# Softmax denominators by TensorE transposes and VectorE sums, in other steps, and a reordered prologue

**Trace summary.** How to read it: one execution, slowest core, us unless ns; L and a number is a source line. 1 busy time by engine, 2 the same in 40 slices (tenths; PEclk the granted TensorE clock), 3 DMA queues, 4 the chain that set the end, 5 groups by cost and what they waited for, 6 DMA issues and landing times. The chain is left out here.

```text
span 307.6 us, 4591 instructions; the slowest of 8 cores (306.1 to 307.6 us)
## 1 busy us (share of the span) xinstructions
PE 292.1 (95%) x1741; PEld 254.6 (83%) x1741; DVE 259.3 (84%) x403; ACT 192.7 (63%) x253; POOL 35.1 (11%) x60
## 2 busy tenths in 40 slices
PE   6969999999999999999999999999999999989991
PEld 5858887888888888888888888888888998969891
DVE  4597899879987998799879987998789669979795
ACT  2467977586768676867676757674767655414560
POOL 3571200020002000200020002000200000211122
PEclk9999999999999999999999999999999999999996
DMA  6850200200020002000200010000000000000011
GB/s 164 206 109 2 69 2 1 68 2 0 0 70 0 0 2 69 0 2 0 68 4 0 0 36 0 1 2 0 0 2 0 2 0 2 1 1 2 0 36 34
DMA packets 10022, 7.38 MB, mean 24 GB/s; under 512 B 3856, under 2 KB 9488, under 8 KB 10000
## 3 DMA queue, kind: packets, MB, share of 16 engines
q1 hardware_dynamic: 9728, 7.09, 8.7%
q10 hardware_dynamic: 272, 0.00, 0.0%
HBM read 6.56 MB, written 0.52 MB: 23 GB/s over the span
## 5 line engine op out<-in xcount | busy, mean ns | idle before, releaser
L398 ACT ACTIVATE p<-ps_s 128x1024 f32<-128x1024 f32 x64 | 65.8, 1028 | 63.1 <-PE ps_s L925 63.0
L555 DVE TENSOR_TENSOR p_lo<-p,p_hi 128x1024 fp32r<-128x1024 f32 x64 | 77.7, 1216 | 24.5 <-ACT p_hi L399 24.1
L399 ACT ACTIVATE p_hi<-ps_s 128x1024 fp32r<-128x1024 f32 x64 | 65.7, 1026 | 0.0
L940 PE MATMUL ps_out<-p_hi,v_lo 128*128 128x512 f32 (+1 forms) x144 | 55.2, 384 | 0.5 <-DVE p_lo L555 0.5
L940 PE MATMUL ps_out<-p_lo,v_hi 128*128 128x512 f32 (+1 forms) x144 | 53.6, 372 | 0.0
L925 PE MATMUL ps_s<-qT_hi,kT_lo 128*128 128x512 f32 (+1 forms) x144 | 53.3, 370 | 0.0
L940 PE MATMUL ps_out<-p_hi,v_hi 128*128 128x512 f32 (+1 forms) x144 | 53.3, 370 | 0.0
L925 PE MATMUL ps_s<-qT_hi,kT_hi 128*128 128x512 f32 (+1 forms) x144 | 53.1, 368 | 0.0
L925 PE MATMUL ps_s<-qT_lo,kT_hi 128*128 128x512 f32 (+1 forms) x144 | 53.1, 368 | 0.0
L566 DVE TENSOR_TENSOR sum_a<-sum_a,p 128x1024 f32<-128x1024 f32 x28 | 34.1, 1218 | 0.0
L925 PEld LDWEIGHTS ps_s<-qT_lo,kT_hi 128*128 128x128 f32 x144 | 27.2, 189 | 5.0
(11 more groups left out here) (163 smaller groups left out, 547.5 us busy)
## 6 DMA issues: line engine op xcount, KB each, us to landing
wq_raw<-in_L_attn_Wq_dram SPq DMA_DIRECT2D x8, 256.0 KB, 3.6
wo_raw<-in_L_attn_Wout_dram SPq DMA_DIRECT2D x8, 256.0 KB, 2.8
x_own<-in_L_attn_x_dram SPq DMA_DIRECT2D x2, 256.0 KB, 3.5
x_other<-in_L_attn_x_dram SPq DMA_DIRECT2D x2, 256.0 KB, 4.2
out_dram<-y SPq DMA_DIRECT2D x4, 128.0 KB, 1.7
wkv_raw<-in_L_attn_Wkv_dram SPq DMA_DIRECT2D x1, 256.0 KB, 5.9
wi_gate<-in_L_ffn_w_gate_dram SPq DMA_DIRECT2D x1, 256.0 KB, 5.5
wi_up<-in_L_ffn_w_up_dram SPq DMA_DIRECT2D x1, 256.0 KB, 6.3
```

The source lines that it names most:

```text
L398: act.activation(p32[n % NB][:, :], ps_s[n % 2][:, :], ACT.Exp, scale=SCALE)
L399: act.activation(p_hi[n % NB][:, :], ps_s[n % 2][:, :], ACT.Exp, scale=SCALE).then_inc(p_hi_done, 1)
L555: nc.vector.tensor_tensor(p_lo[n % NB][:, :], p32[n % NB][:, :], p_hi[n % NB][:, :], ALU.subtract).then_inc(p_lo_done, 1)
L940: ins = pe.matmul(ps_out[:, q], v[a][:, t, :], (p_hi, p_lo)[w][n % NB][:, j * (W // per):(j + 1) * (W // per)], start=(t == 0 and m == 0), ...
```

**Timings so far.**

| what | value |
|---|---|
| time, median of 3 | 309.66 us (309.31 to 310.47) |
| the profiled execution: time, span | 309.4 us, 307.6 us |
| the cores' spans | 306.1 to 307.6 us |
| granted TensorE clock, mean per core | 0.992 to 0.997 |
| busy in the span: TensorE, VectorE, ScalarE, GpSimd | 95%, 84%, 63%, 11% |
| 45 to 240 us: TensorE, VectorE, ScalarE busy | 194.73, 171.50, 134.43 of 195 us |
| 0 to 25 us: TensorE, VectorE, ScalarE busy | 19.88, 16.29, 11.15 of 25 us |

**Task.**

```python
def _L0_attn_ref(x, g_norm, Wq, Wkv, Wout, g_out):      # 16 heads of 128, one shared k and v
    xn = _layernorm(x, g_norm)
    q, kv = xn @ Wq, xn @ Wkv
    k, v = kv[..., :DIM_HEAD], kv[..., DIM_HEAD:]
    ...                                                  # q and k are L2-normalised and scaled
    attn = softmax(einsum('bhid,bjd->bhij', q, k))
    out = einsum('bhij,bjd->bhid', attn, v)
    return _layernorm(out.reshape(B, N, HEADS * DIM_HEAD) @ Wout, g_out)

x = _layernorm(x + _L0_attn_ref(x, ...))                 # x is (4, 1024, 256), float32
x = _layernorm(x + _L0_ffn_ref(x, ...))                  # gate, up, down with int8 weights, 256 -> 1024 -> 256
```

**Change tried.** The column of ones goes. TensorE now transposes each 128 x 128 tile of `p_sum` into `ps_aux` (512 columns of it for a full head in place of 8), and VectorE sums each transposed tile along its free axis before it takes the reciprocal. The even head's denominators are queued in step 3 in place of step 5, ahead of q's transposes in step 4, which now wait for VectorE's sum; the wait for q's low part moves to step 6. VectorE's split of the next q weights moves from step 0 to step 5 of a pair. In the prologue ScalarE's high half of the second q weights moves behind the other rows' evacuation, and VectorE takes each group's normalisation ahead of a sum of q's squares.

```diff
-    AT_Q, AT_DEN_ODD, AT_Y_ODD, AT_QT, AT_DEN_EVEN, AT_Y_EVEN = 0, 1, 2, 4, 5, 6
+    AT_Q, AT_DEN_ODD, AT_Y_ODD, AT_DEN_EVEN, AT_QT, AT_Y_EVEN = 0, 1, 2, 3, 4, 6
...
-        ones = sb("ones", [P, 2], F32)
...
+        den = sb("den", [P, 2, HT], F32)
...
-            return ps_aux[:, start:start + 2 * len(tiles(e))].rearrange("p (t n) -> p t n", n=2)
+            return ps_aux[:, start:start + P * len(tiles(e))].rearrange("p (t n) -> p t n", n=P)
...
# ScalarE, prologue
             x_evac(1)
-            wq_split(1)
             q_evac(0, ps_s[1])
             kv_evac(0, ps_out)
             x_evac(2)
             qt_evac(0, 0, ps_s[0][:, 0:OWN])
             x_evac(3)
+            wq_split(1)
...
# VectorE
             def den_inverse(e):
                 dve.wait_ge(den_mm, e + 1)
                 ts = tiles(e)
-                nc.vector.reciprocal(rden[:, e % 2, ts.start:ts.stop], den_ps(e)[:, :, 0]).then_inc(den_inv, 1)
+                nc.vector.tensor_reduce(den[:, e % 2, ts.start:ts.stop], den_ps(e), AX.X, ALU.add).then_inc(den_sum, 1)
+                dve.wait_ge(den_sum, e + 1)
+                nc.vector.reciprocal(rden[:, e % 2, ts.start:ts.stop], den[:, e % 2, ts.start:ts.stop]).then_inc(den_inv, 1)
...
-            for hd in range(2):
-                q_norm_sum(0, hd)
-            for g in range(2, NT // PT):
-                x_apply(g)
+            x_apply(2)
+            q_norm_sum(0, 0)
+            x_apply(3)
+            q_norm_sum(0, 1)
...
                     if s == 0:
                         sum_unit(2 * k, 2)
-                        if k + 2 < PAIRS:
-                            wq_split(k + 2)
...
                     if s == UH + 1:
                         sum_unit(2 * k + 1, 3)
                         sum_fold(2 * k + 1)
+                        if k + 2 < PAIRS:
+                            wq_split(k + 2)
...
# TensorE
                 pe.wait_ge(p_summed, e + 1)
                 for i in range(len(tiles(e))):
-                    ins = pe.matmul(den_ps(e)[:, i], p_sum[e % 2][:, i * P:(i + 1) * P], ones[:, :], start=True, stop=True)
+                    ins = pe.transpose(den_ps(e)[:, i], p_sum[e % 2][:, i * P:(i + 1) * P], ident[:, :])
...
-                    if s == AT_QT:
+                    if s == AT_DEN_EVEN:
                         if k >= 1:
                             pe.wait_ge(y_added, 2 * k)
+                        else:
+                            pe.wait_ge(q_copied, k + 2)
+                        denominators(2 * k)
+                    if s == AT_QT:
+                        pe.wait_ge(den_sum, 2 * k + 1)
                         for hd in range(2):
                             q_transpose(k + 1, hd, ps_aux[:, hd * OWN:(hd + 1) * OWN])
-                    if s == AT_DEN_EVEN:
+                    if s == AT_Y_EVEN:
                         pe.wait_ge(qt_lo, 2 * k + 4)
-                        denominators(2 * k)
-                    if s == AT_Y_EVEN:
                         project(2 * k)
```

More of the change, by code:

```diff
@@ L156, in bass_mqa_postln_swiglu_core @@
         a_done, p_summed = map(sem, ("a_done", "p_summed"))
-        den_mm, den_inv, ot_hi, ot_lo, y_mm, y_added = map(
-            sem, ("den_mm", "den_inv", "ot_hi", "ot_lo", "y_mm", "y_added"))
+        den_mm, den_sum, den_inv, ot_hi, ot_lo, y_mm, y_added = map(
+            sem, ("den_mm", "den_sum", "den_inv", "ot_hi", "ot_lo", "y_mm", "y_added"))
         post_step, post_mv, post_eps, post_rstd, x2_done = map(
@@ L167, in bass_mqa_postln_swiglu_core @@
         y_stats = [sem(f"y_stats{t}") for t in range(HT)]
-        CONSTS, F_DMAS, F_CASTS = 7, 6, 6
+        CONSTS, F_DMAS, F_CASTS = 6, 6, 6
         AT_START, AT_X, AT_KEYS, AT_NORM, AT_TURN = 11, (2, 4), 2, 8, 2
@@ L277, in _ @@
             nc.gpsimd.memset(ident[:, :], 0.0).then_inc(const_ready, 1)
-            nc.gpsimd.memset(ones[:, :], 1.0).then_inc(const_ready, 1)
             nc.gpsimd.memset(half_neg[:, :], -0.5).then_inc(const_ready, 1)
```

**Outcome.** The edit saved 1.4% of the run time.

The changed kernel takes 306.24 us (median of 4, 305.76 to 307.35) against 310.07 us (309.31 to 311.41) of the kernel before beside it. The ratio on record is 0.9863, with a 95% interval of 0.9817 to 0.991; the two medians alone give 0.988. Ratios, and the medians of the experiments, are of fast runs alone: executions in which the cores of one die ran longer at a lower granted clock are left out. In the profiled execution the slowest core's span goes from 307.6 to 304.4 us.

The account below looks back on a forecast made before the run. TensorE was taken to set the attention's pace: 9.5 us saved (denominators, q's low part, prologue), less 2.5 us of new waits and 0.8 us of tail sums, net about 6.2 us; 303.5 us predicted, range 300.3 to 307.5 us.

Parts of the forecast that it names:

- 96% busy: VectorE from 45 to 240 us: sums add about 12 us where it has 23 us free, leaving it some 96% busy.
- the price of a head: A head's denominators on TensorE: four records in place of eight, 0.105 us a record, shed about 0.42 us.
- The price of VectorE's sum: VectorE's sum over 128 x 512: 0.68 us, with its semaphore some 0.75 us a head, about 12 us in all.
- a new wait in the loop: TensorE waits for `ps_aux` or the sum ahead of q's transposes: 0.3 to 0.4 us a pair, 2.5 us over seven pairs.
- the 1.8 us of waiting for q's low part: Denominators waited 1.8 us for q's low part; in step 6 that wait should be over before TensorE comes.
- 1.0 us in the prologue: A late weight load held back q's squares on ScalarE; of TensorE's 1.56 us idle for the other rows, 1.0 us counted.
- the last pair and the end: Credited at the loop's rate, 0.42 us a full head and half that a half item, less up to 0.8 us.
- the sums in the tail: VectorE's sums of the half items put up to 0.8 us on the tail.
- 6.7 us from the denominators: TensorE's saving over 14 full heads at 0.42 us each and four half items at half of that: 6.7 us.

Follow-up runs that it names:

- the one that keeps the matmuls against ones: The changed kernel with matmuls against a column of ones and the single reciprocal back, moved steps and new prologue kept: 30.52 us a pair, 0.9978 of before (0.994 to 1.0016).

**Why the prediction was right in direction and range, and its gain over half too large.**

**The main cause.** TensorE sets the pace of the loop, and the change gives it half as many records for the denominators. Four tiles take 0.35 us (odd head) and 0.41 us (even head) from the first transpose to the next unit, where the matmuls against ones took 0.81 and 0.83 us: 0.88 us less a pair. A new wait of 0.22 us takes part of it back, and a pair of heads got 0.79 us shorter (30.75 to 29.96 us). With the transposes and sums, and the q weights' split moved out of VectorE's step 0, and nothing else changed, a pair took 29.85 us and the kernel 0.987 of before (0.983 to 0.991), as good as the whole change (0.9863, 0.9817 to 0.991).

**The transposes alone are not enough.** With them and nothing else a pair took 30.45 us and the kernel stayed at 0.9976 of before (0.9933 to 1.0018). VectorE's new sum (0.68 us) then queues behind the split of the q weights (0.68 us), and TensorE waits for the odd head's reciprocal, 0.56 us a pair. The whole change with only that split put back into step 0 took 30.56 us a pair and 310.1 us, beside 310.7 us of the kernel before. The prediction did not name this move at all. It took the sums' cost as a share of VectorE's free time and put VectorE at 96% busy (over the second to the sixth pair it measured 93%, after 88%), when the question was what stands ahead of the sum in its queue.

**Right: the price of a head.** What TensorE sheds for one head's denominators, worked out as 0.42 us from eight records of 0.105 us against four, measured 0.46 us (odd) and 0.42 us (even). The price of VectorE's sum, 0.68 us for 128 x 512 elements, was exact. The Trainium skill (VectorE: DVE Perf Modes, Rules for kernel authors) calls a reduction the slowest operation of VectorE. Here it is no slower than the other float32 operations of the same width: a subtraction of 512 columns takes 0.69 us. The Trainium skill (TensorE: Matmul & The Clock Gate, Terms) gives the transpose mode as four times faster for float32; here a head's four tiles went from 0.81 to 0.35 us, but from matmuls of two columns, not from transposes by another way, so no run here tests that figure.

**Right: a new wait in the loop.** The prediction had TensorE wait for `ps_aux`, or for the sum, 0.3 to 0.4 us a pair. TensorE waits 0.22 us (0.19 to 0.24 by core) ahead of the even head's denominators, for VectorE to have added up the projection that still lies in `ps_aux`.

**Wrong: the 1.8 us of waiting for q's low part.** The prediction credited the change with the end of this wait ahead of the even head's denominators. The 1.8 us were read from the weight load's waits and counted as time of TensorE. Here the weight loads waited while the matmuls ahead of them still streamed, and that cost nothing: the matmul itself waited 0.3 us in all, in the first pair, and in the later pairs the scores group ahead of the denominators took 1.39 us like any other. The matmul's own line in the waits from 45 to 240 us before:

```profile
PE ps_aux L948 <- DVE qT_lo L549: 0.3, 1, 0.3
```

The step that failed is this term of the sum: 0.3 us, not 1.8.

**Wrong: 1.0 us in the prologue.** The prediction had ScalarE's split of late second q weights hold up the prologue, and counted 1.0 us for moving it. It read one core, the slowest, and took its late weights for the kernel's rule. On another core of the kernel before (timeline, ScalarE and TensorE) they were there in time:

```profile
11.10 0.63 ACT L345 ACTIVATE wq_hi<-wq_raw 128x512 fp32r<-128x512 f32 x1 [0.87 <-DMA wq_raw<-in_L_attn_Wq_dram]
13.19 1.09 ACT L382 ACTIVATE q_sq<-ps_s 128x512 f32<-128x512 f32 x2 [1.46 <-PE ps_s L899]
...
15.87 1.23 PE L871 MATMUL ps_aux<-ident,xhat 128*128 128x128 f32 x8
```

ScalarE split the weights while it waited for q's projection anyway, and TensorE had no idle time ahead of the other rows. In the kernel with only the transposes and the moved split, which keeps the old prologue, two cores show the late case again (18.6 and 18.7 us), here one of them:

```profile
14.58 0.63 ACT L346 ACTIVATE wq_hi<-wq_raw 128x512 fp32r<-128x512 f32 x1 [4.28 <-DMA wq_raw<-in_L_attn_Wq_dram]
...
17.71 1.31 PE L874 MATMUL ps_aux<-ident,xhat 128*128 128x128 f32 x8 [1.53 <-DVE xhat L501]
```

So six of eight cores have the same prologue of 17.2 us before the change, five of eight after it. The new order guards against late weights: of the cores of all profiles whose granted clock was 1.00 to the end of the prologue, 6 of 25 with the old order took 17.6 to 18.7 us and none of 28 with the new order over 17.3 us. How much that is worth for the slowest core of a run was not settled by whole times: with only the prologue put back the ratio was 0.9922 (0.9883 to 0.996) against 0.9863 (0.9817 to 0.991).

**Wrong: the last pair and the end.** The prediction's sum credited three heads and four half items there with 2.1 us and took 0.8 us off for the sums in the tail. They lost 0.9 us instead: the stretch from the loop's last q projection to the last product with v went from 54.8 to 55.1 us, and the stretch from there to the end from 38.8 to 39.4 us. In that stretch the output projections wait for VectorE's reciprocal, so what TensorE saves turns into waiting, and each sum lengthens the wait. With matmuls against ones put back for the last five items these stretches took 54.2 and 38.7 us: the sums there cost 1.5 us, with the shorter TensorE work already set off.

**The account.** Predicted: 6.7 us from the denominators, 1.8 from the wait for q's low part and 1.0 from the prologue, less 2.5 for the new wait and 0.8 for the sums in the tail, net 6.2 us. By the profiles' stages: 4.9 us in six pairs, less 0.3 in the last pair and 0.6 at the end, 0 in the prologue of most cores, so 4.0 us; the medians differ by 3.8 us. The overcounts of the wait (1.5 us), the prologue (1.0 us) and the last pair and end (2.2 us) add up to more than the miss, since the loop's new wait came lower than it was set, and 0.8 us came that no term names: that the errors in part cancelled is luck. The slowest core's span in the two profiles fell by 3.2 us only. The slowest core after began its first q projection 2.0 us later (12.0 us in place of 9.9), which nothing in the change touches, and its prologue took 17.6 us where the slowest before took 18.7.

**What stays open.** About 0.13 us a pair, 0.8 us of the 4.9, is not in the denominators or in any wait. The groups of scores and products with v take 1.37 to 1.40 us in every later profile, where the profile of before has 1.39 to 1.41. The kernel with only the transposes and the one that keeps the matmuls against ones both show it, though they share no moved or changed work, and the kernel before was profiled once; so whether the change causes it is not shown.

**What to carry to other kernels.**

When work goes from the pacing engine to another, look up what stands ahead of it in the other engine's queue and when the pacing engine asks for the answer: here 0.68 us of unrelated work in the wrong step decided between 0.3 and 0.9 us a pair. Where a kernel's last stage runs on waits for the helper, keep the old form there. And count a wait as time of TensorE only where the matmuls behind it start late, and read a prologue on several cores before a transfer's lateness is taken for the rule.

**What was not expected of the hardware.**

With the sums at the end the clock fell on part of the cores. TensorE waits 1.8 to 1.9 us for a reciprocal between its warm-up matmuls and a projection, in each kernel that has the sums there; without them it waits 1.3 to 1.4 us. Two cores of the changed kernel, 8 us from the last product with v (stretch, its length, busy times of TensorE, its weight loads, VectorE, ScalarE and GpSimd, then the granted clock, the DMA share and GB/s):

```profile
262.90:270.90 8.00, 6.17 (x30) 5.32 (x29) 5.52 (x14) 0.98 (x2) 0.89 (x2) 0.79 0.00 0
...
263.20:271.20 8.00, 6.01 (x38) 4.72 (x37) 6.30 (x16) 0.98 (x2) 0.89 (x2) 1.00 0.01 2
```

On the first the clock falls soon after the wait from its level of 2.4 GHz to that of 1.2 GHz for some 3 us, matmuls of 0.28 us take 0.41, and the end takes 40.2 us in place of 39.4. Of the 40 cores profiled with the sums at the end 18 show this (granted clock 0.79 to 0.85 in that stretch), of the 24 without them none. The kernels with the sums also have transposes there in place of matmuls against ones, so that the longer wait is the cause is not shown, and what tells the 18 from the other 22, with the same wait, is open.
